# Turning normalised rows by a DRAM round trip and VectorE 32x32 blocks instead of TensorE transposes

## The edit

The first tile of each part is turned as before. Each of the other tiles is stored to DRAM after its normalisation and loaded again by four DMAs, one for each quadrant of 32 partitions: quadrant a gets the features 128a to 128a+127 of the rows, with row i of each 32 on partition i. Four VectorE transposes in 32x32 blocks, reading every fourth element, then give four chunks with the features on the partitions (feature 4p+c on partition p of chunk c). Wq, W_r, W_k and the mu columns take their rows in that order. In part 2 the remainder `x_l` moves from VectorE to GpSimd, and ScalarE reads the chunk from SBUF. The order of the normalisation and of the loads shifts to earlier steps.

```diff
+def load_by_quadrant(sp, to, rows, landed):
+    src = rows.rearrange("(t i) (a e) -> a i t e", i=QD, e=P)
+    for a in range(QUADS):
+        sp.dma_start(to[a * QD:(a + 1) * QD, :, :], src[a]).then_inc(landed, 16)
...
-            v = w.rearrange("(c p) n -> p c n", p=P)
+            v = w.rearrange("(p c) n -> p c n" if w is d["Wq"] else "(c p) n -> p c n", p=P)
...
+        def x_tile(m, steps_ahead):
+            n, left = (m + 2 + steps_ahead) // SPT, (m + 2 + steps_ahead) % SPT
+            return n if left == 0 and 1 <= n < TILES else None
         def norm_at(m):
-            T = (m + 1) // SPT + 1
-            return T if (m + 1) % SPT == 0 and 1 <= T < TILES else None
+            return 1 if m == -1 else x_tile(m, 4) if m >= 2 else None
+        def turn_at(m):
+            return 1 if m == 1 else x_tile(m, 2) if m > 1 else None
...
+                    n = x_tile(m, 3) if m > 0 else 1 if m == 0 else None
+                    if n is not None:
+                        sp.wait_ge(xn_out, 16 * n)
+                        if n > 1:
+                            sp.wait_ge(q_mm, PAIRS * (n - 1))
+                        load_by_quadrant(sp, rows_q[n % 2], d["xn"][n * TOK:(n + 1) * TOK, :], xq_in)
...
+                    n = norm_at(m)
+                    if n is not None:
+                        sp.wait_ge(xn_ready, TT * n + TT)
+                        sp.dma_start(xn_t[n], xa).then_inc(xn_out, 16)
...
-                        before, done = x_chunks(m - 1)
-                        if done:
-                            pe.wait_ge(xl_done, DC * before + done[-1] + 1)
                         guard(c, pa)
...
-                    for n in chunks:
-                        if n % 2 == 0:
-                            pe.wait_ge(maxt_done, m + 2)
-                        else:
-                            pe.wait_ge(ql_done, e + 2)
-                        transposes(T, n)
...
@@ GpSimd, part 2
+                    n = x_tile(m, 1)
+                    if n is not None and n > 1:
+                        x_lo(n, 0)
+                        x_lo(n, 1)
                     pool.wait_ge(norm_step, 4 * m + 2)
...
                     o_lo(2 * m)
                     o_lo(2 * m + 1)
+                    if n is not None:
+                        for c in range(0 if n == 1 else 2, DC):
+                            x_lo(n, c)
...
@@ VectorE, part 2
+                def transpose_rows(n, c):
+                    dve.wait_ge(xq_in, LANDED * n)
+                    nc.vector.transpose(x_t32[n % 2][:, c, :], rows_q[n % 2][:, :, c::DC]).then_inc(xt_done, 1)
...
+                    if n is not None:
+                        transpose_rows(n, 0)
+                        transpose_rows(n, 1)
                     q_lo(e)
+                    if n is not None:
+                        transpose_rows(n, 2)
+                        transpose_rows(n, 3)
...
                     q_lo(e + 1)
-                    if not outputs:
-                        for n in chunks:
-                            x_lo(T, n)
...
@@ part 3, TensorE and then VectorE
-            if not (type(n) is int and n == LAST):
-                for c in range(DC):
-                    transposes(n + 1, c)
...
                 keep_last(n + 1, i == TPB3 - 1)
+                dve.wait_ge(carry, n + 2)
+                for c in range(DC):
+                    dve.wait_ge(xq_in, LANDED * (n + 1))
+                    nc.vector.transpose(xt[:, c, 1:1 + N3], rows_q3[:, :, c::DC]).then_inc(xt_cp, 1)
                 mixes(n + 1, 0)
```

More of the change, by code:

```diff
@@ L44 @@
 ONE = 1
+QD = 32
+QUADS = P // QD
+def load_by_quadrant(sp, to, rows, landed):
+    src = rows.rearrange("(t i) (a e) -> a i t e", i=QD, e=P)
+    for a in range(QUADS):
+        sp.dma_start(to[a * QD:(a + 1) * QD, :, :], src[a]).then_inc(landed, 16)
+LANDED = 16 * QUADS
 def split_passes(nc, out, w_h, w_l, x_h, x_l, first, last):
@@ L362, in two_banks, with in_wraw @@
             return ctx.enter_context(nc.psum_tensor(name, [P, 2, 512], F32))
-        def in_wraw(name, third, shape):
-            return nc.alloc_sbuf_tensor_at(name, shape, F32R, offset=t["wraw_at"] + third * 4 * DC * D)
+        def in_wraw(name, third, shape, dt=F32R):
+            return nc.alloc_sbuf_tensor_at(name, shape, dt, offset=t["wraw_at"] + third * 4 * DC * D)
         def here():
@@ L384, in part2 @@
         x_h = in_wraw("x_h", 0, [P, 2, DC, TOK])
+        rows_q = [in_wraw(f"rows_q{i}", i, [P, TT * QUADS, P], F32) for i in range(2)]
         at["x_l1"] = here()
-        x_l = [in_wraw("x_l0", 2, [P, DC, TOK]), sb("x_l1", [P, DC, TOK], F32R)]
+        x_t1, x_l1 = both_types("x_t1", "x_l1", [P, DC, TOK])
+        x_t32 = [in_wraw("x_t0", 2, [P, DC, TOK], F32), x_t1]
+        x_l = [in_wraw("x_l0", 2, [P, DC, TOK]), x_l1]
         at["q"] = here()
@@ L406, in part2 @@
         xr_in, x1_out = [sem(f"xr_in{j}") for j in range(TT)], [sem(f"x1_out{j}") for j in range(TT)]
-        xh_done, xl_done = sem("xh_done"), sem("xl_done")
+        xn_out, xq_in, xh_done, xl_done = sem("xn_out"), sem("xq_in"), sem("xh_done"), sem("xl_done")
         q_mm, qh_done, ql_done = sem("q_mm"), sem("qh_done"), sem("ql_done")
@@ L416, in part2 @@
         x1_t = d["x1"].rearrange("(n j p) d -> n p j d", p=P, j=TT)
+        xn_t = d["xn"].rearrange("(n j p) d -> n p j d", p=P, j=TT)
         UNITS = TILES * PAIRS
@@ L422, in part2 @@
         KK, VV = 2, 4
-        x_banks_first = [pa[:, 0, :], pa[:, 1, :], pb[:, 0, :], pb[:, 1, :]]
+        x_banks = [pa[:, 0, :], pa[:, 1, :], pb[:, 0, :], pb[:, 1, :]]
         y_banks_last = [pb[:, 0, :], pb[:, 1, :], pu[0][:, 0, :], pu[0][:, 1, :]]
@@ L432, in place @@
             return u // PAIRS, u % PAIRS
-        def x_bank(n, c):
-            return pa[:, c % 2, :] if n else x_banks_first[c]
         def outputs_at(m):
@@ L443, in output_of @@
             return i // PAIRS, i % PAIRS // TT, i % TT
-        def x_chunks(m):
-            T, q = m // SPT + 1, m % SPT
-            return (T, (2 * q, 2 * q + 1)) if 0 <= m and q < DC // 2 and T < TILES else (T, ())
+        def x_tile(m, steps_ahead):
+            n, left = (m + 2 + steps_ahead) // SPT, (m + 2 + steps_ahead) % SPT
+            return n if left == 0 and 1 <= n < TILES else None
         def norm_at(m):
-            T = (m + 1) // SPT + 1
-            return T if (m + 1) % SPT == 0 and 1 <= T < TILES else None
+            return 1 if m == -1 else x_tile(m, 4) if m >= 2 else None
+        def turn_at(m):
+            return 1 if m == 1 else x_tile(m, 2) if m > 1 else None
         def opens_batch(p, T):
@@ L474, in load_x @@
                 def load_x(n):
-                    sp.wait_ge(xt_done, DC * n)
+                    if n == 1:
+                        sp.wait_ge(xt_done, DC)
+                    else:
+                        sp.wait_ge(xn_out, 16 * (n - 1))
                     sp.dma_start(xa[:, :, :], x_t[n]).then_inc(xa_in, 16)
@@ L500, in _ @@
                     b = T // TPB
-                    if q == 2 and 0 <= T < TILES - 2:
+                    n = x_tile(m, 3) if m > 0 else 1 if m == 0 else None
[4 more added lines that the diff above has]
+                        load_by_quadrant(sp, rows_q[n % 2], d["xn"][n * TOK:(n + 1) * TOK, :], xq_in)
+                    if q == 0 and 0 <= T < TILES - 2:
                         load_x(T + 2)
                     if m == STEPS - SPT - 2:
-                        sp.wait_ge(xt_done, DC * TILES)
+                        sp.wait_ge(xn_out, 16 * (TILES - 1))
                         load_first_rows()
@@ L539, in _, with first_transposes @@
             def _(pe):
-                def transposes(n, c):
+                def first_transposes(c):
                     if c == 0:
-                        pe.wait_ge(xn_ready, TT * n + TT)
+                        pe.wait_ge(xn_ready, TT)
                     for j in range(TT):
-                        last = nc.tensor.transpose(x_bank(n, c)[:, j * P:(j + 1) * P], xa[:, j, c * P:(c + 1) * P], ident[:, :])
+                        last = nc.tensor.transpose(x_banks[c][:, j * P:(j + 1) * P], xa[:, j, c::DC], ident[:, :])
                     last.then_inc(xt_done, 1)
@@ L548, in query @@
                     n, p = place(u)
-                    if p == 0:
-                        pe.wait_ge(xl_done, DC * n + DC)
                     w = slice(p * P, (p + 1) * P)
                     for k in range(DC):
+                        if p == 0:
+                            pe.wait_ge(xl_done, DC * n + k + 1)
                         last = split_passes(nc, pa[:, u % 2, :], t["wq_h"][:, k, w], t["wq_l"][:, k, w],
@@ L624, in _ @@
                 for c in range(DC):
-                    transposes(0, c)
+                    first_transposes(c)
                 pe.wait_ge(pick_set, 2)
@@ L631, in _ @@
                     a, c, e = 2 * m, 2 * m + 2, 2 * m + 4
-                    T, chunks = x_chunks(m)
                     if m >= -1:
@@ L711, in _ @@
```

(117 more changed lines are left out.)

## What the kernel has to compute

```python
def xattn(q_in, ctx, mask, Wq, bq, Wk, bk, Wv, bv, Wo, bo):
    qw = (q_in @ Wq + bq).reshape(B, M, 16, 64)
    kw = (ctx @ Wk + bk).reshape(B, N, 16, 64)
    vw = (ctx @ Wv + bv).reshape(B, N, 16, 64)
    a = einsum('bmhd,bnhd->bhmn', qw, kw) / sqrt(64)
    a = softmax(where(mask[:, None, None, :], a, -inf))
    return einsum('bhmn,bnhd->bmhd', a, vw).reshape(B, M, 1024) @ Wo + bo

def ffn(x, W_r, W_k, W_v, mu_r, mu_k):
    x_prev = concatenate([zeros, x[:, :-1, :]], axis=1)
    xr = mu_r * x + (1 - mu_r) * x_prev
    xk = mu_k * x + (1 - mu_k) * x_prev
    return sigmoid(xr @ W_r) * (square(relu(xk @ W_k)) @ W_v)

x = x + xattn(layernorm(x), ctx, mask, ...)
out = x + ffn(layernorm(x), ...)
```

## The kernel as it stood

| what | value |
|---|---|
| time, median of 3 runs | 1836.12 us (1835.38 to 1836.58) |
| the profiled execution, its time and its span | 1835.14 us, 1833.3 us |
| mean granted clock of TensorE | 0.991 |
| TensorE (PE) busy | 1771.2 us, 97% |
| VectorE (DVE) busy | 1379.3 us, 75% |
| ScalarE (ACT) busy | 1086.1 us, 59% |
| GpSimd (POOL) busy | 788.5 us, 43% |
| DMA | 115.82 MB, mean 63 GB/s |
| VectorE from 1540 to 1632 us (part 3) | 75.91 us busy of 92 |
| VectorE remainder of a query `q_l` (L898), 128x512 | mean 751 ns, x128, idle before them 131.4 us |
| VectorE remainder `x_l` (L893), 128x512 | median 686 ns |
| GpSimd remainder `e_l` (L838), 128x512 | mean 1299 ns, x256 |
| a load of 1024 KB of rows | 5.4 us from issue to landing |

### Profiler output for the unedited kernel

One profiled execution on the slowest core, in us unless ns is written; L12 is line 12 of the kernel. 1 busy time (PEld: TensorE's weight loads), 2 busy tenths in 40 slices (PEclk: granted clock), 3 DMA queues, 4 the chain that ended last, 5 costly groups with the idle time before them and its releaser, 6 DMA issues. The chain is left out here.

```text
span 1833.3 us, 24378 instructions
## 1 busy us (share of the span) xinstructions
PE 1771.2 (97%) x9232; PEld 1439.0 (78%) x9232; DVE 1379.3 (75%) x2067; ACT 1086.1 (59%) x1611; POOL 788.5 (43%) x608
## 2 busy tenths in 40 slices
PE   7779999999999999999999999999999999999999
PEld 6668788887778787878888787877788888888887
DVE  6657778778687777787786877777788778778855
ACT  5266676666666676766666666664545445444542
POOL 4235445455455454454554554552333233233332
PEclk9889999999999999999999999999999999999999
DMA  9600201311202122012032021222111211211201
GB/s 323 203 24 1 70 24 46 92 47 47 70 1 70 42 74 70 24 47 69 24 92 70 1 70 34 83 73 89 47 47 63 76 47 46 92 47 46 69 24 46
DMA packets 84229, 115.82 MB, mean 63 GB/s; under 512 B 24080, under 2 KB 32656, under 8 KB 84112
## 3 DMA queue, kind: packets, MB, share of 16 engines
q1 hardware_dynamic: 78464, 105.87, 17.9%
q10 hardware_dynamic: 5648, 8.39, 1.2%
HBM read 72.30 MB, written 41.94 MB: 62 GB/s over the span
## 5 line engine op out<-in xcount | busy, mean ns | idle before, releaser
L838 POOL TENSOR_TENSOR e_l<-e,e_h 128x512 fp32r<-128x512 f32 x256 | 323.6, 1299 | 186.3 <-ACT e_h L753 186.3
L842 POOL TENSOR_TENSOR o_l<-o,o_h 128x512 fp32r<-128x512 f32 x128 | 164.7, 1287 | 343.6 <-DVE res L914 285.8
L49 PE MATMUL pa<-x_h,wq_h 128*128 128x512 f32 x512 | 209.6, 409 | 2.5 <-DVE x_l L893 1.6
L49 PE MATMUL pb<-wo_h,o_h 128*128 128x512 f32 x504 | 205.1, 407 | 0.3 <-DVE nmax L904 0.3
L753 ACT ACTIVATE e<-pu,mask_bias 128x1024 f32<-128x1024 f32 x128 | 142.8, 1116 | 103.8 <-PE pu L587 103.8
L50 PE MATMUL pa<-x_l,wq_h 128*128 128x512 f32 x512 | 202.5, 396 | 0.0
L51 PE MATMUL pa<-x_h,wq_l 128*128 128x512 f32 x512 | 202.0, 394 | 0.0
L50 PE MATMUL pb<-wo_l,o_h 128*128 128x512 f32 x504 | 199.3, 395 | 0.0
L51 PE MATMUL pb<-wo_h,o_l 128*128 128x512 f32 x504 | 199.0, 395 | 0.0
L898 DVE SCALAR_TENSOR_TENSOR q_l<-pa,bq_col,q_h 128x512 fp32r<-128x512 f32 x128 | 96.1, 751 | 131.4 <-ACT q_h L738 129.4
L911 DVE TENSOR_TENSOR res<-pu,o 64x512 f32<-64x512 f32 x128 | 88.9, 695 | 74.5 <-ACT o L764 71.9
(11 more groups left out here) (195 smaller groups left out, 4733.5 us busy)
## 6 DMA issues: line engine op xcount, KB each, us to landing
rows<-in_x_dram SPq DMA_DIRECT2D x16, 1024.0 KB, 5.4
xr<-in_x_dram SPq DMA_DIRECT2D x64, 256.0 KB, 2.7
x_scratch<-xr SPq DMA_DIRECT2D x64, 256.0 KB, 2.4
out_dram<-res SPq DMA_DIRECT2D x15, 1024.0 KB, 5.2
x<-x_scratch SPq DMA_DIRECT2D x12, 1024.0 KB, 8.1
rows<-x_scratch SPq DMA_DIRECT2D x4, 1024.0 KB, 8.0
wraw<-in_L_xattn_Wk_dram SPq DMA_DIRECT2D x2, 1024.0 KB, 9.5
wraw<-in_L_xattn_Wv_dram SPq DMA_DIRECT2D x2, 1024.0 KB, 8.9
```

What stands on the lines that cost most here:

```text
L49: nc.tensor.matmul(out, w_h, x_h, start=first, stop=False)
L838: nc.gpsimd.tensor_tensor(e_l[:, s % 2, h, :], e32[:, s % 2, h, :], e_h[:, s % 2, h, :], ALU.subtract).then_inc(el_done, 1)
L842: nc.gpsimd.tensor_tensor(o_l[:, s % PAIRS, :], o32[:, s % PAIRS, :], o_h[:, s % PAIRS, :], ALU.subtract).then_inc(ol_done, 1)
```

## Expected

The prediction took TensorE to bound parts 2 and 3. From 1836 us it took off 68 us (transposes 23 and 25, waits 15.7 and 4.4) and added 12 us for GpSimd and VectorE: 1780 us, range 1764 to 1812 us.

## Measured

Run time went down by 1.7%.

The changed kernel took 1803.72 us (median of 4 runs, 1800.18 to 1806.65) against 1835.75 us for the kernel before beside it; the ratio is 0.9825 (95% interval 0.9807 to 0.9844), 32 us less. The forecast was 1780 us, within 1764 to 1812 us.

The account below looks back on a forecast made before the run.

Parts of the forecast that it names:

- TensorE bounds both parts, so what leaves it leaves the time: Parts 2 and 3: TensorE is busy 97% of the span, so removed transposes shorten the time if other engines keep up.
- Part 2: 1.6 us of transposes and 1.3 us of waits off each tile, 12 us in all given back: Part 2: transposes save 23 us over fifteen tiles, waits 15.7 and 4.4 us; GpSimd and VectorE cost 12 us.
- 0.5 had been put down: Part 2: GpSimd's last two added remainders push the exponential's remainders back, costing 0.5 us a tile.
- 0.3 us put down for VectorE: Part 2: VectorE's share of the time given back, 0.3 us a tile.
- Part 3: 25 us, because the transposes fit into VectorE's idle time, and the stores and loads, with more than ten us of slack, are hidden: Part 3: sixteen TensorE transposes leave, 1.66 us a tile, 25 us in all; VectorE's fit its 5.9 us idle, transfers hidden.
- The way to a slower kernel: a transpose of 2 us or more: Strided transposes of 2 us or more make VectorE bound part 3, part 2 loses the same: about 1860 us; slower 0.10.
- The price of a transpose, 0.7 to 1.45 us: Four VectorE transposes a tile, 0.69 to 0.75 us each alone, 1.45 beside GpSimd: 2.8 to 5.8 us a tile.

## Afterwards

### Why the prediction was right in its direction and too large

**What decided the outcome.** The kernel is 32 us faster because part 2 no longer turns its rows on TensorE: part 2 is 31.7 us shorter in the profile, and with part 3 put back as it was the kernel took 1803.69 us, against 1803.72 us for the whole change. Part 3, 579.2 us in both profiles, gave nothing: the turned rows come back from DRAM later than VectorE is ready for them, and what TensorE saved went into waiting for them. The forecast was 56 us less, and the 24 that are missing are part 3's.

**TensorE bounds both parts, so what leaves it leaves the time.** Right. A tile of part 2 fell from 72.1 to 70.0 us. In part 3 tiles that got their rows in time fell from 35.3 to 33.5 us.

**Part 2: 1.6 us of transposes and 1.3 us of waits off each tile, 12 us in all given back.** Right within 1 us: 31 us forecast, 31.7 measured. One of the two steps with transposes lost 1.5 us, the other 0.8. The missing 0.7 us a tile fit GpSimd, whose added remainders delay those of the exponentials and for which 0.5 had been put down; that is read from its timeline, which shows 0.3 us of it as TensorE's wait, and was not tried by itself. The 0.3 us put down for VectorE are not there: transposes that took 0.69 instead of 1.08 us left the tile at 70.0 us. The two misses cancel, which is luck.

**Part 3: 25 us, because the transposes fit into VectorE's idle time, and the stores and loads, with more than ten us of slack, are hidden.** The first half holds: with the rows loaded early, from data that needed no round trip, the kernel took 1786.5 us with all of VectorE's added work in place. The second half is the step that failed: the slack of more than ten us was not there. VectorE was ready for the turned rows 5.2 us after the store of the rows in the first tile and 13.6 to 15.1 us after it in the next thirteen, and the round trip took 12.5 us in the first and 15.2 to 17.8 in the others. With the rows early and the normalisations moved, all of it came back: 1780.47 us, 23 us less. About 11 of them are the first tile's (41.7 against 30.7 us) and some 12 the others'. Three things took them:

- The first tile has no step of slack at all. Its rows are normalised just before they are needed, and the 12.6 us of the round trip left TensorE idle for 7.7 us.
- In the other tiles the rows' store was issued late, behind normalisations that stand late in the step, and their load then stood behind the output store of 1024 KB and landed 9.1 to 12.8 us after its issue. So VectorE waited 0.8 to 4.3 us for them in thirteen tiles (42.0 us with the first and the last one, 7.4 and 7.3 us, of which the last cost nothing). With the normalisations alone moved earlier the kernel took 1802.47 us: the rows were in DRAM in time, but the load, behind the output store in the queue, waited for the results of the tile before. With the load moved ahead of that store as well it took 1786.71 us, the load landed in 7.2 to 8.0 us, and only the first tile waited. The load's place alone, with the normalisations left late, was not tried.
- ScalarE's four normalisations, 2.9 us, had moved to a place just ahead of the next relu. This makes TensorE wait for relu, 3.5 us at the first tile and still 4.5 us there with early rows. Moving them ahead of the mixes alone gave 1 us; together with early rows it gave 6 (1786.50 to 1780.47 us), 4.4 of them in part 3.

The longest idle times also lowered the granted clock (mean 0.84 from 1256 to 1300 us, with idle times of 7.7 and 3.5 us), so that products 0.23 us apart came 0.43 us apart. That made the two tiles with 1.9 and 2.3 us of waiting some 4 us longer. In other runs waits of 1.7 and 1.8 us had no such stretch behind them.

The Trainium skill, page "DMA: Bandwidth & Descriptors", section "Anatomy of one DMA — SWDGE (gpsimd) path", says that DMA engines don't wait on semaphores: the wait happens on the issuing sequencer, ahead of the dispatch. The section is on DMAs that GpSimd issues; here SyncE issues them, and the traces agree: with the normalisations alone moved ahead, the store of the rows was issued at 1376.0 us and the load that reads them at 1397.5 us, although such a store lands in 4.3 us; in between the queue waited for the results of the tile before.

**The way to a slower kernel: a transpose of 2 us or more.** It didn't come about; they took 1.08 us, 4.1 us a tile in part 3.

**The price of a transpose, 0.7 to 1.45 us.** It held, and the stride decides within it.

### What to carry to other kernels

An operation that leaves a saturated engine gives back its distance in the row of work (eight transposes, 0.78 us), whatever duration each shows; but its replacement by a round trip through DRAM is only free if it fits between the moment when the data exist and the moment when the next engine is ready for them, here 14 us and not the 33.5 us of a step. Find both moments in the timeline. Then read the issuing queue's program order for every new transfer: which wait and which large store stand in front of it, and how long a load takes to land beside them. Look at the first tile by itself, as it has no step before it to hide in; with a longer idle time on TensorE, add what the clock costs behind it.

### What the runs showed of the hardware

- A VectorE transpose in 32x32 blocks of 128x512 fp32 takes 0.69 us when it reads neighbouring elements and 1.08 us when it reads every fourth, 16 bytes apart. The Trainium skill, page "SBUF — State Buffer", section "Door 1: The DMA port swizzle (why `[64,N]` ≈ `[32,N]`)", says that each access which crosses to a new 16-byte line pays a penalty. The two runs agree with it: with the stride every element lies in another line, and it cost 0.40 us for 512 elements.
- A quadrant load of 256 KB, 512 bytes to a piece, landed in 4.9 us (median) and 6.6 us at most in the kernel with the loads ahead of the output store. In the changed kernel those of part 3 from the second tile on, with a store of 1024 KB just ahead and mostly a load of 1024 KB just behind, took 7.6 us (median) and 9.8 us at most; store and load were not told apart.
- After 1.9 us of idle time products went on at 0.23 us apart for about 1 us and only then slowed to 0.43 us for some 3 us (granted clock 0.50 from 1396.2 to 1399.3 us), 1.2 GHz in place of 2.4. So a part of what a wait costs comes behind it, here about 1.7 us. In other runs the clock stayed up after waits of 1.7 us (kernel before, at 1307.9 us) and 1.8 us (transposes of neighbouring elements, at 1626.5 us).
